# Sharing the score pads of two passes, and spending the memory on feed-forward buffers and a new order

## What was changed

The query pads are written over the key pads, so a pad tile has two slots instead of four, and ScalarE may write the query pads of a tile only when its first score pass is done. The h3 tiles get a second pair, alternating between pairs of tiles. The ring of x2b grows from 4 to 6, that of cw from 4 to 6, and that of the context inputs (RC) from 8 to 10. All call lists, of the DMA queue and of the four engines, and the table of PSUM banks are replaced by new ones, in which the feed-forward follows its tile at a greater distance. 12 of the 38 `warm` matmuls at the start and 22 of the 28 `warm_end` matmuls are gone. The arithmetic is the same.

```diff
-RC = 8
+RC = 10
 RT = 2
-NB = {'parts_s': 2, 'parts_c': 1, 'cw': 4, 'vaug_s': 3, 'vaug_c': 4, 'xres_s': 2, 'xres_c': 4, 'x3t': 1}
+NB = {'parts_s': 2, 'parts_c': 1, 'cw': 6, 'vaug_s': 3, 'vaug_c': 4, 'xres_s': 2, 'xres_c': 4, 'x3t': 1, 'x2b': 6, 'h3': 2}
...
-        pads = {c: ring(f"pads_{c}", [P, 4, KC, M, P], NB[f"parts_{c}"], F32R) for c in "sc"}
+        pads = {c: ring(f"pads_{c}", [P, 2, KC, M, P], NB[f"parts_{c}"], F32R) for c in "sc"}
...
-        h3_hi, h3_lo = [sb(f"h3_{p}", [P, KC, M * P], F32R) for p in ("hi", "lo")]
+        h3_hi, h3_lo = [ring(f"h3_{p}", [P, KC, M * P], NB["h3"], F32R) for p in ("hi", "lo")]
...
-                pad_hi, pad_lo = (2, 3) if turned else (0, 1)
-                for n, (a, b) in enumerate(((hi, pad_hi), (lo, pad_hi), (hi, pad_lo))):
+                for n, (a, b) in enumerate(((hi, 0), (lo, 0), (hi, 1))):
...
-                    last = act.activation(pad(c, t)[:, 2:4, :, a, :], part(c, t)[:, 0:2, :].bitcast(F32).rearrange("p x (j q) -> p x j q", j=KC),
+                    last = act.activation(pad(c, t)[:, :, :, a, :], part(c, t)[:, 0:2, :].bitcast(F32).rearrange("p x (j q) -> p x j q", j=KC),
                                           ACT.Copy, scale=half[:, a:a + 1])
...
-                plus(x3[t % R], C0[:, j * E:(j + 1) * E], x2b[t % R]).then_inc(s["x3"], 1)
+                plus(x3[t % R], C0[:, j * E:(j + 1) * E], x2b[t % NB["x2b"]]).then_inc(s["x3"], 1)
```

The end of TensorE's list, from the last cross attention on:

```diff
-            fs_(13); fy_(12); pe.wait_ge(s["maxc0"], 16); trzc_(15); pe.wait_ge(s["zt_c"], 16); p2c_(15)
-            pe.wait_ge(s["fexp"], 14); y_c_(14); pvc0_(15); pe.wait_ge(s["expc1"], 16); pvc1_(15); warm_end(8)
-            pe.wait_ge(s["norm_c"], 16); y_c_(15); trfa_(13); trx3_(14); warm_end(10); trx3_(15); warm_end(4)
-            f1a_(14); pe.wait_ge(s["fatt_t"], 14); f1a_(15); f1b_(14); pe.wait_ge(s["gela"], 15); f1b_(15); f2a_(14)
...
+            pe.wait_ge(s["ftan"], 11); pe.wait_ge(s["maxc0"], 16); trzc_(15); pe.wait_ge(s["x2"], 15); trx3_(13)
+            pe.wait_ge(s["zt_c"], 16); p2c_(15); f1a_(12); pvc0_(15); pe.wait_ge(s["expc1"], 16); pvc1_(15)
+            f1a_(13); pe.wait_ge(s["ot_c"], 16); f1b_(12); pe.wait_ge(s["norm_c"], 16); pe.wait_ge(s["gela"], 13)
+            y_c_(15); f2a_(12); pe.wait_ge(s["gelb"], 13); trx3_(14); pe.wait_ge(s["x2"], 16); f1b_(13)
+            pe.wait_ge(s["hlb"], 13); f2b_(12); pe.wait_ge(s["gela"], 14); fy0_(11); f2a_(13)
+            pe.wait_ge(s["gelb"], 14); trx3_(15); trfa_(11); pe.wait_ge(s["hlb"], 14); f2b_(13); f1a_(14)
...
```

In ScalarE's list the query pads of a tile, `qp_s_` and `qp_c_`, now come behind a wait for its first pass:

```diff
-            qp_s_(4); act.wait_ge(s["kvc"], 5); ct_hi_(5); act.wait_ge(s["trc"], 4); h_c_(3); kh_c_(3); exps0_(4)
+            x2t_hi_(3); act.wait_ge(s["p1s"], 5); qp_s_(4); act.wait_ge(s["nmr3"], 2); xh3_(1); zt_s_(4); h3_hi_(1)
```

More of the change, by code:

```diff
@@ L105, in build @@
         ct_f = [rows_in[:, R + i, :].rearrange("p (k q) -> p k q", k=KC) for i in range(RC)]
-        cw_x2b = sb("cw_x2b", [P, NB["cw"] + R, E])
+        cw_x2b = sb("cw_x2b", [P, NB["cw"] + NB["x2b"], E])
         cw = [cw_x2b[:, i, :] for i in range(NB["cw"])]
-        x2b = [cw_x2b[:, NB["cw"] + i, :] for i in range(R)]
+        x2b = [cw_x2b[:, NB["cw"] + i, :] for i in range(NB["x2b"])]
         vaug = {c: ring(f"vaug_{c}", [P, H * VW + VW], NB[f"vaug_{c}"]) for c in "sc"}
@@ L275, in _ @@
[L275 to L279, removed]
@@ L282, in _ @@
+            sp.wait_ge(s["xres_s"], 12); ldx_(15); ldx_(13); ldc_(12); store_(3); store_(4); store_(5); ldxt_(14)
+            ldxt_(15); store_(6); ldc_(14); store_(7); ldc_(15); store_(8); store_(10); store_(9); store_(11)
+            store_(13); store_(12); store_(14); store_(15)
             for q in st_o:
@@ L563, in _ @@
[L563 to L587, removed]
@@ L708, in _ @@
-            warm_end(2); pe.wait_ge(s["ftan"], 14); pe.wait_ge(s["x3"], 15); trf_(14); pe.wait_ge(s["x3"], 16)
-            trf_(15); pe.wait_ge(s["x3t"], 15); fs_(14); fy0_(14); warm_end(2); pe.wait_ge(s["x3t"], 16); fs_(15)
-            trfa_(14); warm_end(1); pe.wait_ge(s["fatt_t"], 15); fy_(14); fy0_(15); trfa_(15); warm_end(1)
-            pe.wait_ge(s["fatt_t"], 16); fy_(15)
+            pe.wait_ge(*setup("cen_sv")); nb_sv_(0); nb_sqk_(0); pe.wait_ge(*setup("hi_sqk")); warm(4)
+            pe.wait_ge(*setup("lo_sqk")); qk_(0); warm(4); pe.wait_ge(*setup("b_sqk")); vs_(0); warm(1)
@@ new lines, in _ @@
+            pe.wait_ge(s["tqk"], 1); fold1_(0); pe.wait_ge(ld["wc"], 16); cm_cq_(0); pe.wait_ge(s["v_s"], 1)
+            nb_cq_(0); pe.wait_ge(s["addqk"], 1); trs_(0); warm(2); pe.wait_ge(*setup("cen_cq")); qk_(1)
+            pe.wait_ge(s["l_s"], 1); vs_(1); pe.wait_ge(s["kh_s"], 1); p1s_(0); pe.wait_ge(ld["wo"], 32)
+            pe.wait_ge(s["v_s"], 2); fold2_(0); pe.wait_ge(s["xt_lo"], 3); qk_(2); pe.wait_ge(*setup("b_out"))
+            trzs_(0); warm(1); pe.wait_ge(s["zt_s"], 1); p2s_(0); pe.wait_ge(s["addqk"], 2); trs_(1)
@@ new lines, in _ @@
+            pe.wait_ge(ld["wf1"], 16); bf1m_(0); pe.wait_ge(s["tqk"], 3); pvs0_(0); pvs1_(0)
+            pe.wait_ge(*setup("lo_ckv")); kvc_(0); pe.wait_ge(s["ot_s"], 1); vs_(2); pe.wait_ge(s["kh_s"], 2)
+            p1s_(1); y_s_(0); warm(2); pe.wait_ge(s["x1"], 1); trs_(2); warm(7); pe.wait_ge(s["v_c"], 1); trzs_(1)
+            pe.wait_ge(*setup("lo_t2")); vcw_(0); pe.wait_ge(s["zt_s"], 2); trx2_(0); p2s_(1)
+            pe.wait_ge(s["x2t_lo"], 1); qc_(0); warm(1); pe.wait_ge(s["l_s"], 3); pvs0_(1); warm(1)
@@ new lines, in _ @@
+            pe.wait_ge(s["exps1"], 2); pvs1_(1); p1s_(2); pe.wait_ge(s["ct_lo"], 2); vcw_(1)
+            pe.wait_ge(s["addqc"], 1); trc_(0); qk_(3); warm(3); pe.wait_ge(s["l_c"], 1); vs_(3)
+            pe.wait_ge(s["kh_c"], 1); p1c_(0); pe.wait_ge(s["v_s"], 4); y_s_(1); pe.wait_ge(s["cw"], 2); kvc_(1)
+            pe.wait_ge(s["maxc0"], 1); trzc_(0); trx2_(1); pe.wait_ge(s["zt_c"], 1); p2c_(0)
+            pe.wait_ge(s["v_c"], 2); trzs_(2); pe.wait_ge(s["x2t_lo"], 2); qc_(1); pe.wait_ge(s["ct_lo"], 3)
@@ new lines, in _ @@
+            vcw_(2); pe.wait_ge(s["zt_s"], 3); pe.wait_ge(s["addqk"], 4); trs_(3); pe.wait_ge(s["expc1"], 1)
+            p2s_(2); pe.wait_ge(s["l_s"], 4); pvc0_(0); pvc1_(0); pe.wait_ge(s["addqc"], 2); trc_(1)
+            pe.wait_ge(s["xt_lo"], 5); vs_(4); pe.wait_ge(s["ot_c"], 1); pvs0_(2); pvs1_(2); pe.wait_ge(s["v_s"], 5)
+            kvc_(2); pe.wait_ge(s["kh_c"], 2); p1c_(1); y_s_(2); pe.wait_ge(s["v_c"], 3); qk_(4)
+            pe.wait_ge(s["maxc1"], 2); trzc_(1); trx2_(2); pe.wait_ge(s["zt_c"], 2); p2c_(1)
@@ new lines, in _ @@
+            pe.wait_ge(s["l_c"], 4); pvs0_(4); pe.wait_ge(s["exps1"], 5); pvs1_(4); pe.wait_ge(s["kh_c"], 4)
+            p1c_(3); pe.wait_ge(s["tqk"], 7); f1b_(0); pe.wait_ge(s["gela"], 1); f1a_(1); f2a_(0)
+            pe.wait_ge(s["gelb"], 1); pe.wait_ge(s["maxc1"], 4); trzc_(3); vcw_(5); pe.wait_ge(s["zt_c"], 4)
+            p2c_(3); pe.wait_ge(s["gela"], 2); y_s_(4); pe.wait_ge(s["cw"], 6); y_c_(2); trx2_(4); kvc_(5)
+            pe.wait_ge(s["x2t_lo"], 5); qc_(4); pvc0_(3); pe.wait_ge(s["expc1"], 4); pvc1_(3)
@@ new lines, in _ @@
+            pe.wait_ge(s["zt_c"], 5); trf_(0); p2c_(4); pe.wait_ge(s["x3t"], 1); fs_(0); y_s_(5)
+            pe.wait_ge(s["l_s"], 7); kvc_(6); trx2_(5); pe.wait_ge(ld["wt1"], 16); pe.wait_ge(s["fexp"], 1); fy0_(0)
+            pe.wait_ge(s["v_c"], 7); trx3_(3); pe.wait_ge(s["x2t_lo"], 6); trf_(1); p1s_(6)
+            pe.wait_ge(s["h3_lo"], 4); trfa_(0); qc_(5); pe.wait_ge(s["fatt_t"], 1); fs_(1); fy_(0)
+            pe.wait_ge(s["tqc"], 6); vs_(7); pe.wait_ge(s["ftan"], 1); pvc0_(4); pvc1_(4); pe.wait_ge(s["v_s"], 8)
@@ new lines, in _ @@
+            f2a_(4); pe.wait_ge(s["l_c"], 9); f1a_(5); pe.wait_ge(s["tqk"], 11); f1b_(5); pe.wait_ge(s["kh_c"], 9)
+            p1c_(8); pe.wait_ge(s["gela"], 6); trzs_(9); vs_(10); f2b_(4); pe.wait_ge(s["addqk"], 11)
+            pe.wait_ge(s["zt_s"], 10); trs_(10); f2a_(5); pe.wait_ge(s["maxc1"], 9); p2s_(9)
+            pe.wait_ge(s["l_s"], 11); trzc_(8); pe.wait_ge(s["gelb"], 6); qk_(11); y_c_(7); pe.wait_ge(s["hlb"], 6)
+            f2b_(5); pe.wait_ge(s["tqk"], 12); pvs0_(9); pe.wait_ge(s["exps1"], 10); pvs1_(9)
@@ new lines, in _ @@
+            pe.wait_ge(s["h3_lo"], 9); qk_(13); pe.wait_ge(s["tqc"], 12); trfa_(6); vs_(13)
+            pe.wait_ge(s["fatt_t"], 7); pvc0_(10); pvc1_(10); pe.wait_ge(s["v_s"], 14); trzs_(12)
+            pe.wait_ge(s["tqk"], 14); fy0_(6); pe.wait_ge(s["zt_s"], 13); trf_(7); fy_(6)
+            pe.wait_ge(s["addqc"], 12); trc_(11); pe.wait_ge(s["x3t"], 8); fs_(7); p2s_(12)
+            pe.wait_ge(s["l_c"], 12); qk_(14); pe.wait_ge(s["fexp"], 8); vcw_(12); pe.wait_ge(s["norm_c"], 11)
+            y_c_(10); pe.wait_ge(s["cw"], 13); pvs0_(12); pe.wait_ge(s["exps1"], 13); pvs1_(12); p1c_(11)
@@ new lines, in _ @@
+            pe.wait_ge(s["x2"], 11); trfa_(7); pe.wait_ge(s["ot_s"], 13); trx3_(9); vs_(14)
+            pe.wait_ge(s["fatt_t"], 8); fy0_(7); fy_(7); pe.wait_ge(s["h3_lo"], 10); trs_(13)
```

(66 more changed lines are left out.)

814 lines of the change are left out of this document (364 added, 450 removed), and 14 rows, old and new, of the table BANK_OF.

## The computation

```python
def layer0(x, y):                       # y = ctx_1024
    h = _ln(x, ln1_g, ln1_b)
    q, k = rope(h @ sa_wq + sa_bq) * scale, rope(h @ sa_wk + sa_bk)   # 16 heads of 16
    x = x + _attn(q, k, h @ sa_wv + sa_bv, causal=True) @ sa_wo + sa_bo
    h = _ln(x, ln2_g, ln2_b)
    q, k = rope(h @ ca_wq + ca_bq) * scale, rope(y @ ca_wk + ca_bk)
    x = x + _attn(q, k, y @ ca_wv + ca_bv, causal=False) @ ca_wo + ca_bo
    h = _ln(x, ln3_g, ln3_b)
    return x + gelu(h @ fc1_w + fc1_b) @ fc2_w + fc2_b                # 256 -> 1024 -> 256

def layer1(x, ctx):                     # x = layer0(x, ctx)
    attn = softmax(x @ ctx.T)
    cat = concatenate([x, attn @ ctx], -1)
    return tanh(cat @ trans_W + trans_b) + x
```

## The kernel as it stood

| what | value |
|---|---|
| time, median of 3 runs | 484.66 us (482.41 to 485.46) |
| profiled execution: its time | 483.01 us |
| its span on the slowest core | 481.1 us |
| TensorE (PE) busy | 442.3 us, 92% |
| VectorE (DVE) busy | 365.4 us, 76% |
| ScalarE (ACT) busy | 300.1 us, 62% |
| GpSimd (POOL) busy | 145.6 us, 30% |
| one maximum over half a tile's scores, on DVE | 1214 ns |
| spans of the 8 cores | 477.8 to 481.1 us |

### Profiler output for the unedited kernel

The page is one execution under the profiler, slowest core; times in us unless marked ns, Lnnn a source line. Parts: engine busy times, 40 slices in busy tenths (PEclk is TensorE's granted clock), DMA queues, the critical chain, the costliest instruction groups (busy, mean ns, idle before and its releaser), DMA issues. The chain is left out here.

```text
span 481.1 us, 13605 instructions; the slowest of 8 cores (477.8 to 481.1 us)
## 1 busy us (share of the span) xinstructions
PE 442.3 (92%) x5530; PEld 361.5 (75%) x5530; DVE 365.4 (76%) x765; ACT 300.1 (62%) x616; POOL 145.6 (30%) x248
## 2 busy tenths in 40 slices
PE   4979998999999999899899999999999997997896
PEld 3667776798768877788678877887779875975694
DVE  4988999786997789968879598869886888645421
ACT  1146465497666946786758745776768665763364
POOL 0461252420353125501462052503533154010401
PEclk9988999999999999999999999999999999997899
DMA  6780010200000011001101000010000000000000
GB/s 181 204 286 2 1 35 3 57 1 25 1 25 1 13 35 46 1 24 36 42 20 53 3 13 12 17 31 1 25 1 1 12 14 1 2 3 0 24 0 34
DMA packets 11551, 15.48 MB, mean 32 GB/s; under 512 B 1376, under 2 KB 9952, under 8 KB 11232
## 3 DMA queue, kind: packets, MB, share of 16 engines
...
## 5 line engine op out<-in xcount | busy, mean ns | idle before, releaser
L1503 POOL TENSOR_TENSOR rstd<-bmv,eps_t 128x1 f32<-128x1 f32 x48 | 11.2, 232 | 195.1 <-DVE bmv L943 130.4
L834 DVE TENSOR_REDUCE z_c<-sc 128x8 f32<-128x1024 f32 x32 | 38.0, 1214 | 3.6 <-PE sc L388 3.5
L834 DVE TENSOR_REDUCE z_s<-sc 128x8 f32<-128x1024 f32 x32 | 38.8, 1216 | 2.3 <-PE sc L375 2.2
L1258 ACT ACTIVATE pt_c<-sc 128x1024 f32<-128x1024 f32 x32 | 31.6, 1022 | 11.7 <-PE sc L398 11.6
L388 PE MATMUL sc<-pads_c,parts_c 32*128 32x256 f32 x768 | 32.1, 297 | 4.4 <-ACT zt_c L1237 1.8
L1258 ACT ACTIVATE pt_s<-sc 128x1024 f32<-128x1024 f32 x32 | 31.6, 1025 | 4.3 <-PE sc L375 3.8
L388 PEld LDWEIGHTS sc<-pads_c,parts_c 32*128 32x128 f32 x768 | 25.9, 188 | 11.1 <-ACT zt_c L1237 4.2
L388 PE MATMUL sc<-pads_s,parts_s 32*128 32x256 f32 x768 | 31.9, 297 | 0.7 <-DVE z_c L834 0.5
L388 PEld LDWEIGHTS sc<-pads_s,parts_s 32*128 32x128 f32 x768 | 25.4, 187 | 7.2 <-issue 3.9
L1505 POOL TENSOR_TENSOR rstd<-rstd,mhalf 128x1 f32<-128x1 f32 x48 | 27.2, 566 | 3.8
L1499 POOL TENSOR_TENSOR qkf_s<-tqk,consts 128x512 f32<-128x512 f32 x16 | 21.6, 1349 | 16.6 <-DVE tqk L813 16.6
...
## 6 DMA issues: line engine op xcount, KB each, us to landing
...
```

The lines of the kernel that those rows point to most:

```text
L834: return dve.tensor_reduce(z[c][:, :].rearrange("p (r b) -> p r b", r=G)[:, 2 * h:2 * h + 2, 0:G], sc[:, 2 * h:2 * h + 2, :].rearrange("p ...
L1258: return act.activation(pt[c][:, 2 * half:2 * half + 2, :, :].rearrange("p r g q -> p r (g q)"), sc[:, 2 * half:2 * half + 2, :], ACT.Exp)
L1503: pool.tensor_tensor(rstd[k - 1][:, :], bmv[k - 1][:, 1:2], eps_t[:, :], ALU.add).then_inc(var[k], 1)
```

## On the chip

The kernel now needs 6.1% less time.

| what | before | after |
|---|---|---|
| time, median | 484.03 us | 455.42 us (452.53 to 456.16) |
| ratio to before, 95% interval | 1 | 0.939 (0.933 to 0.945) |
| profiled execution: its time; span of its slowest core | 483.01; 481.1 us | 452.53; 450.8 us |
| spans of the 8 cores | 477.8 to 481.1 us | 447.9 to 450.8 us |
| TensorE busy | 442.3 us, 92% | 426.8 us, 95% |

What follows compares the result with a forecast made beforehand. The prediction took TensorE to bound the kernel. It summed 5 us (end), 1 us (start) and 2 us (middle), less 1.5 us for the shared pads, to 6.5 us below 484.7: 478 us, range 471 to 485.

Steps and rivals of the forecast that it cites:

- TensorE bounds the kernel.: Whole kernel: TensorE sets the time, with 17.5 us idle in the middle 360 us and 9.7 us in the last 61.
- The freed memory changes nothing by itself.: Whole kernel: the memory freed by the change gives no gain of its own; it matters only through the order.
- But it matters through the order, by x2b and h3: Six x2b buffers and a second h3 pair let feed-forward of tiles 12 and 13, some 100 matmuls, follow the last cross attention.
- The end: 22 fillers go for work, 5 us.: Behind the last cross attention: useful matmuls replace 22 fillers of about 0.25 us, 5.5 us, counted as 5 us saved.
- The start 1 us, the middle 2 us.: Start: 12 of 38 fillers go, 3 us, counted as 1. Middle: waits such as 4.2 us for xhat shrink, 2 us.
- Shared pads cost 1.5 us.: Second score passes: ScalarE may write query pads only after the first score pass reads the key pads, adding 1.5 us.
- The strongest way to slower, 489.5 us by late query pads.: Late query pads delay 32 second score passes 0.4 us each, 12.8 us: 489.5 us; slower by over 1% had chance 0.09.

## Review

### Why the prediction was wrong

**The main cause of the 28.6 us** is the new interleaving of all call lists (with the PSUM banks that go with it). It leaves TensorE fewer places with nothing useful to do: its gaps and filler matmuls together fell from 50.7 to 25.4 us, 25.3 of the 30.3 us by which the span fell. The same buffers with the old lists and banks take 491.0 us, with the new ones 455.4 us. No single property of the order that was tried alone gives this. The greater distance of the feed-forward behind its tile (its lag), put alone into the old interleaving, takes 507.2 us, and removing the end's fillers alone takes 0.4% more than before. The effect is local. Two kernels followed the new lists for one half and the old ones, with that lag, for the other. Away from the seam each half took the time that its own lists give it: the second half 304.1 us in the old lists (303.4 in the kernel that has them throughout) and 275.5 us in the new (277.1). Of single stretches, one early took 44.0 us in the new lists against 52.8 in the old, one near the end 33.6 against 38.1, and one late in the middle 54.4 against 54.7, with 3.8 us more of TensorE's busy time in the new.

The forecast gain was 6.5 us, and the span fell by 30.3 us. Counted by the time in which TensorE does no useful work at the full clock, and by the closer packing of its matmuls, the 23.8 us between the two divide like this: 12.2 us at the end (5 forecast, 17.2 measured), 1.4 us at the start (1 forecast, 2.4 measured), 8.7 us in the middle (2 forecast; the rest of the gain, 10.7 us, was made there) and 1.5 us for the shared pads, whose cost did not show.

Point by point:

- *"TensorE bounds the kernel."* This step failed. TensorE is busy 92% of the span, but the time follows its work only in part. With one pass in three of the feed-forward left out, 25 us of its work in the old order and 23 us in the new, the kernel before takes 8.2 us less and the kernel after 7.9 us less; 17 and 18 us become idle. In these two runs TensorE's waits for VectorE's maxima rose, from 2.1 to 7.8 us and from none to 3.3 us. I read this as a chain that runs back and forth between TensorE, VectorE and ScalarE for each tile (scores, maximum, second scores, exponentials, values), and whose waits other tiles' work fills more or less well; the profile does not follow such a chain through the span, so this is argued and not shown. Reading the kernel as full at 92%, I looked for gains only in single waits and in the price of the fillers. The Trainium skill warns of this reading: "Perfetto Trace Analysis", section "Identifying the Most-Contended Engine", says that the busy share of the matmuls is no good measure of how near TensorE is to its limit. Its reason there is the pipelining; the case here adds, in its own numbers, that at a share of 92% to 95% two thirds or more of the removed work turned into idle time.
- *The freed memory changes nothing by itself.* Right in kind. The buffers alone, with the shared pads, take 491.0 us, 1.25% more than before. *But it matters through the order, by x2b and h3*: wrong for these two. With x2b back at 4 and one h3 pair, the new order takes 452.7 us, the same. What the order leans on is the ring of cw (context through the upper part of the last matrix). In the kernel before it is read and written at its limit: tile 10's entry is written as tile 6's last read ends. These are the two rows of the timeline (start, duration, engine and line):

```profile
273.15 0.59 PE L553 MATMUL B<-cw_x2b,fatt_t 128*128 128x256 f32 x2
...
273.78 0.42 DVE L718 TENSOR_TENSOR cw_x2b<-A,bias_rows 128x256 f32<-128x256 f32 x1 [0.23 <-PE B L553]
```

  In the kernel after tile 10's entry is written 49 us before tile 6's is read:

```profile
256.18 0.41 DVE L716 TENSOR_TENSOR cw_x2b<-A,bias_rows 128x256 f32<-128x256 f32 x1
...
305.04 0.60 PE L552 MATMUL A<-cw_x2b,fatt_t 128*128 128x256 f32 x2
```

  So this order, as it stands, can't be run with four entries. That is read from the trace. A search for a new order in the old memory was not made, and how much of the gain it would have found stays open.
- *The end: 22 fillers go for work, 5 us.* The mechanism was right, its size was not, and this is the largest miss. From tile 15's first score pass to the end, gaps and fillers fell from 17.0 to 5.9 us and the cost of the half clock from 6.1 us to nothing, 17.2 us together. The end took in 19.2 us of work that had been earlier, for 2.1 us of time. I had priced the fillers alone, at 0.25 us each (measured: 0.28 us each, 6.1 us for the 22). What useful work replaces is the filler, the gap around it and the half clock behind it. In the kernel before the clock was at 1.2 of 2.4 GHz from 407.8 to 411.3 us, behind a wait of 2.2 us for `xhat`, and from 438.6 to 448.8 us, behind waits of 0.7, 1.1 and 0.5 us within the 4 us ahead (slowest core). In the kernel after, it fell to 1.2 GHz once, from 37.7 to 47.9 us, and in the last 1 to 3 us. The Trainium skill ("TensorE: Matmul & The Clock Gate", section "What's actually happening") says that the throttled level is the default and that activity releases it. The trace of the end agrees: with work in place of the waits, gaps and fillers down to 5.9 us, the clock stayed at 2.4 GHz up to the last 1 to 3 us.
- *The start 1 us, the middle 2 us.* This is the second miss, and the one where the reason was wrong. Up to the first score pass of tile 1 the new order is 2.4 us shorter. From there to that of tile 7 it is 21.4 us shorter with 19.1 us less of useful work, which moves to the end, where it is nearly free. From tile 7 to tile 15, with nearly the same mix of matmuls, it is 8.6 us shorter: gaps 9.8 to 5.0 us, busy time 196.5 to 192.7 us. I had looked at the single wait for `xhat`, 4.2 us, and taken half of it. It did vanish, but the gain is the sum over many small waits and the closer packing. The table of windows cut at fixed times could not show that work moves; cut at the same step of both orders, it does.
- *Shared pads cost 1.5 us.* In the old order they may cost more: with the buffers alone the kernel takes 5.8 us more, and ScalarE sits idle for 12.4 us before the self query pads. In the new order they cost TensorE nothing that its waits show: ScalarE is idle for 4.9 and 3.0 us ahead of the pads, and TensorE never waits for them. These are the groups of the page after:

```profile
L1245 ACT ACTIVATE pads_s<-parts_s,consts 128x512 fp32r<-128x512 f32 x32 | 21.4, 717 | 4.9 <-PE sc L375 4.9
...
L1245 ACT ACTIVATE pads_c<-parts_c,consts 128x512 fp32r<-128x512 f32 x32 | 21.4, 720 | 3.0 <-PE sc L387 3.0
```

- *The strongest way to slower, 489.5 us by late query pads.* Where the lists stayed as they were the time came close to this (491.0 us with the buffers alone), but not by the step named, so that is luck: TensorE's wait for `zt_c` ahead of second score passes stayed at 1.8 us, no wait of it names the pads, and what grew was its wait for `xhat`, from 5.7 to 9.6 us. In the new lists ScalarE waits less long for the first self pass (4.9 us against 12.4 us) and other work stands between.

What stays open: how much of the gain is TensorE's own list, how much those of the other engines and how much the PSUM banks; they were changed together and can't be mixed without losing waits. How the lag and the interleaving share it is open too: the lag alone makes the kernel 4.5% slower, but it may well be needed for the interleaving that wins, since only late work can fill the end.
